# Which chunk of 64 tokens carries ScalarE's and VectorE's side work: pieces of the dense stages and of A's block diagonal given to other chunks

### Which function is being tuned?

```python
def step(S, inp):                       # per token, S is 64x64 for each head
    k_t, q_t, v_t, beta_t, a_t = inp
    S = S * a_t[..., None, None]
    kv_mem = jnp.einsum('bhd,bhde->bhe', k_t, S)
    delta = (v_t - kv_mem) * beta_t
    S = S + k_t[..., :, None] * delta[..., None, :]
    return S, jnp.einsum('bhd,bhde->bhe', q_t, S)
...
ctx = _rmsnorm(ys, norm_w) * silu(gate)
attn = ctx @ Wo.T + bo
...
def _mx_quantize(t, eps=1e-30):         # blocks of 32 features
    scales = jnp.maximum(jnp.max(jnp.abs(blocks), axis=-1) / 7.5, eps)
    return _nearest_on_grid(blocks / scales[..., None], _GRID), scales
...
x = x + _layernorm(attn(_layernorm(x)))
x = x + _layernorm(ffn(_layernorm(x)))  # ffn: xd @ wd.T + bias, both quantized
```

### Which lines change?

No work is added or left out. ScalarE's blocks of A move between chunks (`BLOCKS`; before, 2 blocks in each of the chunks 0 to 3 and 3, 3, 2 in the chunks 4 to 6): in even windows most go to the chunks 3 and 7, in odd windows to 0 to 2 and 7. TensorE's eight transposes ahead of each dense layer (slots 4 and 11), before 2, 2 and 4 in the three parts of the slot, are 4, 4 and 0, so none stands behind the wait of `take_off` for the next chunk. The statistics of the second norm go from slot 14 to slot 0 of the next pair, with their root from ScalarE's slot 14 to its slot 1; the roots of slots 4 and 11 to 5 and 12; the norms of slots 5 and 12 to 6 and 13; the residual from slot 13 to 14. Of the two passes in `magic`, the first goes from slot 8 to slot 7.

```diff
@@ TensorE
-            if n1 == 8:
+            if n0 < n1 == 8:
                 mm.then_inc(*tick(*key))
...
-                    turn_post(s_cx, *((0, 2), (2, 4), (4, 8))[part], ("ctf", p))
+                    turn_post(s_cx, *((0, 4), (4, 8), (8, 8))[part], ("ctf", p))
...
-                    turn_post(s_cx, *((0, 2), (2, 4), (4, 8))[part], ("xdf", p))
+                    turn_post(s_cx, *((0, 4), (4, 8), (8, 8))[part], ("xdf", p))
@@ ScalarE
+        BLOCKS = (((0, 2), (2, 2), (2, 3), (3, 8), (0, 1), (1, 3), (3, 3), (3, 8)),
+                  ((0, 3), (3, 6), (6, 8), (8, 8), (0, 2), (2, 2), (2, 4), (4, 8)))
...
+            if 2 <= q <= NPAIR + 1 and slot == 1:
+                rstd("fst", 94, "frs", q - 2)
...
-                if slot == 4:
+                if slot == 5:
                     rstd("gst", 62, "grs", q - 3)
-                if slot == 5:
+                if slot == 6:
                     e.wait_ge(*at("gnm", q - 3))
                     e.activation(out=s_ff[:], in_=s_ff[:], func=AF.Identity, scale=s_sm[:, 62:63],
...
-                if slot == 11:
+                if slot == 12:
                     rstd("ost", 78, "ors", p)
-                if slot == 12:
+                if slot == 13:
                     e.wait_ge(*at("onm", p))
                     e.activation(out=s_yb[:], in_=s_yb[:], func=AF.Identity, scale=s_sm[:, 78:79],
                                  bias=s_sm[:, 79:80]).then_inc(*tick("ao", p))
-                if slot == 14:
-                    rstd("fst", 94, "frs", p)
...
-                    if c < 4:
-                        expand(w, 1, 2 * c, 2 * c + 2)
-                    if c > 3 and w + 1 < NW:
-                        expand(w + 1, 0, *((0, 3), (3, 6), (6, 8))[c - 4])
...
+                half = 1 if c < 4 else 0
+                if half or w + 1 < NW:
+                    expand(w if half else w + 1, half, *BLOCKS[w % 2][c])
                 post(q, slot)
@@ VectorE
+        def exponent(dst, src):
+
+            return own(e.tensor_scalar(out=dst.bitcast(I32), in0=src.bitcast(I32), scalar1=0x7F800000,
+                                       scalar2=0x00400000, op0=ALU.bitwise_and, op1=ALU.bitwise_or))
+
+        def magic(dst, d):
+
             e.wait_ge(*d)
             return e.tensor_scalar(out=dst, in0=dst, scalar1=1.5, scalar2=MAGIC, op0=ALU.max,
                                    op1=ALU.mult)
...
                 if slot == 0:
+                    e.wait_ge(*at("x1", p))
+                    xr = s_xr[:, (p % 2) * D:(p % 2 + 1) * D]
+                    stats(80, (xr[:, 0:512], xr[:, 512:1024]), "fst", p)
+                if slot == 2:
                     shift(94, "frs", "fnm", p)
...
-                if slot == 8:
+                if slot == 7:
                     e.wait_ge(*at("pv", p))
                     if p >= 1:
                         e.wait_ge(*at("pr", (p - 1, 1)))
-                    magic(s_mg[:], s_ya[:]).then_inc(*tick("mg", p))
+                    exps[0] = exponent(s_mg[:], s_ya[:])
+                if slot == 8:
+                    magic(s_mg[:], exps[0]).then_inc(*tick("mg", p))
...
-                if slot == 5:
+                if slot == 6:
                     shift(62, "grs", "gnm", p)
...
-                if slot == 12:
+                if slot == 13:
                     shift(78, "ors", "onm", p)
-                if slot == 13:
+                if slot == 14:
                     e.wait_ge(*at("ao", p))
                     e.wait_ge(*at("lx%d" % b, p))
                     e.tensor_tensor(xr, xr, s_yb[:], ALU.add).then_inc(*tick("x1", p))
-                if slot == 14:
-                    e.wait_ge(*at("x1", p))
-                    stats(80, (s_xr[:, b * D:b * D + 512], s_xr[:, b * D + 512:(b + 1) * D]), "fst", p)
```

More of the change, by code:

```diff
@@ L1229, in expand @@
             b = w % 2
-            if hp0 == 0:
+            if hp0 == 0 < hp1:
                 e.wait_ge(*at("lad%d" % b, w))
@@ L1237, in expand @@
                 block = e.activation(out=bd[:, :, hp], in_=ad, func=AF.Copy, scale=s_hm[:, hp:hp + 1])
-            if hp1 == NP:
+            if hp0 < hp1 == NP:
                 block.then_inc(*tick("xb%d" % half, w))
+        BLOCKS = (((0, 2), (2, 2), (2, 3), (3, 8), (0, 1), (1, 3), (3, 3), (3, 8)),
+                  ((0, 3), (3, 6), (6, 8), (8, 8), (0, 2), (2, 2), (2, 4), (4, 8)))
         def rstd(src, lo, names, key):
@@ L1393, in weight_max @@
             e.reciprocal(s_fq[:, 64:96], s_fq[:, 32:64]).then_inc(*tick("fam", i))
-        def magic(dst, src):
-            d = own(e.tensor_scalar(out=dst.bitcast(I32), in0=src.bitcast(I32), scalar1=0x7F800000,
-                                    scalar2=0x00400000, op0=ALU.bitwise_and, op1=ALU.bitwise_or))
+        def exponent(dst, src):
+            return own(e.tensor_scalar(out=dst.bitcast(I32), in0=src.bitcast(I32), scalar1=0x7F800000,
+                                       scalar2=0x00400000, op0=ALU.bitwise_and, op1=ALU.bitwise_or))
+        def magic(dst, d):
             e.wait_ge(*d)
@@ L1404, in weight_magic @@
             e.wait_ge(*at("fv", i))
-            magic(s_fm[:], s_fv[:]).then_inc(*tick("fmg", i))
+            magic(s_fm[:], exponent(s_fm[:], s_fv[:])).then_inc(*tick("fmg", i))
         def weight_out(i):
@@ L1571, in shift @@
                             ).then_inc(*tick(name, p))
+        exps = [None]
         def post(q, slot):
```

### What did one profiled run look like?

How to read it: one execution, slowest core, us unless ns; L and a number is a source line. 1 busy time by engine, 2 the same in 40 slices (tenths; PEclk the granted TensorE clock), 3 DMA queues, 4 the chain that set the end, 5 groups by cost and what they waited for, 6 DMA issues and landing times.

```text
span 1618.4 us, 32688 instructions; the slowest of 8 cores (1598.6 to 1618.4 us)
## 1 busy us (share of the span) xinstructions
PE 1163.2 (72%) x9982; PEld 619.7 (38%) x10096; DVE 996.2 (62%) x2435; ACT 770.2 (48%) x2059; POOL 987.4 (61%) x882
## 2 busy tenths in 40 slices
PE   0568888888888427777777877777777767777752
PEld 0234444444444214444433433433443434334320
DVE  1335767776545114566777776777777777767752
ACT  0146565556566313345455455455454454554432
POOL 6123364355232394765797697797797797897522
PEclk9789999999999755658778688887868888879766
DMA  9935444434343689836666666666865775864000
GB/s 157 179 88 183 133 170 149 133 134 171 108 161 119 165 185 195 182 83 131 143 146 143 131 150 151 150 145 137 170 137 126 170 145 118 184 140 102 28 26 26
DMA packets 184690, 222.32 MB, mean 137 GB/s; under 512 B 86819, under 2 KB 107587, under 8 KB 184522
## 3 DMA queue, kind: packets, MB, share of 16 engines
q1 hardware_dynamic: 176570, 207.61, 52.5%
q0 software_dynamic: 7952, 12.62, 5.1%
HBM read 168.49 MB, written 63.96 MB: 144 GB/s over the span
## 4 chain that ended last, share of the span: by engine, by line
PE 41%; DVE 20%; issue 15%; POOL 9%; ACT 8%; DMA 4%; SPq 2%; another core or an unknown queue 1%; DVEq 0%; POOLq 0%; ACTq 0%
PE bank L739 11%; PE bank L921 6%; PE bank L1002 4%; PE bank L911 3%; DMA w_v<-Wv 3%; PE bank L944 2%; PE bank L900 2%; DVE p_ L1542 2%; POOL ya L687 2%; POOL ya L689 2%; DVE p_ L1552 2%; PE bank L884 2%; PE bank L974 2%; DVE p_ L1546 2%; DVE bank L1548 2%
## 5 line engine op out<-in xcount | busy, mean ns | idle before, releaser
L1542 DVE TENSOR_TENSOR p_<-tx_,bank 128x128 f32<-128x128 f32 x256 | 72.4, 283 | 253.2 <-PE bank L921 183.2
L921 PE MATMUL bank<-bd,utc 64*64 64x64 f32 (+3 forms) x1280 | 158.6, 330 | 83.1 <-ACT utc L1213 61.7
L1237 ACT ACTIVATE bd<-ad,hm 128x96 f32<-128x96 f32 (+1 forms) x512 | 187.0, 419 | 38.1 <-DMA sqk<-qm_ 38.1
L569 POOL TENSOR_TENSOR kd_<-kh_,gneg_ 128x1024 f32<-128x1024 bf16 x16 | 30.4, 1902 | 248.1 <-PE bank L765 194.9
L911 PE MATMUL bank<-idf,u_ 128*64 128x128 f32 x224 | 75.6, 338 | 138.5 <-ACT u_ L1223 75.1
L665 POOL TENSOR_TENSOR pd<-are,tx_ 128x512 f32<-128x512 f32 (+2 forms) x96 | 160.7, 1674 | 0.0
L921 PEld LDWEIGHTS bank<-bd,utc 128*64 128x64 f32 (+1 forms) x1280 | 86.2, 169 | 177.8 <-issue 174.2
L1213 ACT COPY utc<-bank 64x128 f32<-64x128 f32 x224 | 57.9, 259 | 200.9 <-PE bank L911 200.9
L1223 ACT COPY u_<-bank 128x32 f32<-128x32 f32 x224 | 40.6, 181 | 213.9 <-DVE p_ L1552 213.7
L944 PE MATMUL bank<-wo_,idb 128*128 128x512 bf16 x297 | 126.1, 489 | 2.0 <-issue 2.0
L911 PEld LDWEIGHTS bank<-idf,u_ 128*64 128x64 f32 x224 | 26.9, 120 | 210.3 <-issue 208.2
(11 more groups left out here) (196 smaller groups left out, 3094.9 us busy)
## 6 DMA issues: line engine op xcount, KB each, us to landing
are<-sdc SPq DMA_DIRECT2D x64, 1024.0 KB, 13.9
x_<-x SPq DMA_DIRECT2D x16, 512.0 KB, 6.5
sk<-k_ SPq DMA_DIRECT2D x16, 512.0 KB, 6.3
skt<-kt_ SPq DMA_DIRECT2D x16, 512.0 KB, 2.9
sqt<-qt_ SPq DMA_DIRECT2D x16, 512.0 KB, 3.6
sa<-am_ SPq DMA_DIRECT2D x16, 512.0 KB, 4.1
sqk<-qm_ SPq DMA_DIRECT2D x16, 512.0 KB, 5.3
lkt<-skt SPq DMA_DIRECT2D x32, 256.0 KB, 16.0
```

The source lines that it names most:

```text
L921: mm = e.matmul(r[h2 * 64:(h2 + 1) * 64, :, lo * 8:hi * 8], s_utc[0:k1, u0 + h2 * 64:u0 + (h2 + 1) * 64], bd[:, h2, :, (lo - 1) * 8:(hi - ...
L1237: block = e.activation(out=bd[:, :, hp], in_=ad, func=AF.Copy, scale=s_hm[:, hp:hp + 1])
L1542: first = e.tensor_tensor(p1, sq4(t3, 0), row4(r3[:, :, 0:4]), ALU.mult)
```

### What were the times without the change?

| | |
|---|---|
| time, median of 3 runs | 1617.29 us (1611.43 to 1675.97) |
| profiled execution, own time | 1619.96 us |
| its span | 1618.4 us (cores 1598.6 to 1618.4) |
| PE busy | 1163.2 us (72%) |
| DVE busy | 996.2 us (62%) |
| POOL busy | 987.4 us (61%) |
| ACT busy | 770.2 us (48%) |
| chain of waits by engine | PE 41%, DVE 20%, issue 15%, POOL 9%, ACT 8%, DMA 4% |

### What happened to the run time?

New time over old: 1.0062, so slower.

The change made the kernel slightly slower: 1622.86 us (median of five runs, 1621.95 to 1625.02) against 1613.3 us for the kernel before beside it, a ratio of 1.0062 with a 95% interval of 1.0042 to 1.0082.

The account below looks back on a forecast made before the run. The prediction took the serial chain of chunks to bound the kernel from 590 us on; 1.1 us from slots 8 to 15 and 0.45 from 0 to 7 made 1.55 a pair, 21 us over some 13.5 pairs: 1596 us, between 1580 and 1611.

Parts of the forecast that it names:

- chunk 12 lost 1.35 us: Chunk 12: ScalarE's late copy of the result, held by transposes behind the next chunk's wait, would come 1.35 us earlier.
- chunk 13 0.35: Chunk 13: shorter ScalarE pieces would gain 0.35 us.
- chunk 5 would gain some 0.75 us: Chunk 5: one block instead of three and the root moved away would give back some 0.75 us.
- the second norm's statistics, put into slot 0: Slot 0: the statistics overfill a gap of 1.1 us and cost chunk 1 about 0.3 us.
- GpSimd would take part of the gain: Before chunk 0: GpSimd's inverses have 0.35 us spare, so slots 8 to 15 shrink by about 1.1 us, not 1.9.
- 1.1 was allowed for: Slots 8 to 15: could shrink by about 1.1 us a pair, not 1.9, because of GpSimd's inverses.
- 0.75 being reckoned: Slot 7: moving VectorE's first rounding pass, 0.68 us, there brings the start of GpSimd's inverses about 0.75 us forward.
- slots 0 to 7 by 0.45: First half of a pair, slots 0 to 7: could shrink by 0.45 us.
- the moved pieces were reckoned to cost nothing: Off the chain: the moves cost nothing, as ScalarE idles over 4 us in each closing chunk, where the blocks go.
- The way to a slower kernel that was named: GpSimd's inverses stretch 1 us beside moved VectorE work and slot 0's statistics delay chunk 1 more: about 1625 us.
- the 1625 us it named: Whole kernel: the time if each pair waits for its inverses; slower by over 2% was given 0.03.

### Why was the prediction wrong?

The forecast was 1596 us, 1.55 us less for each of some 13.5 pairs of windows; measured was a loss of 9.6 us, from 1613.3 to 1622.86. A pair has 16 chunks; its first half is the chunks 0 to 7, its second half 8 to 15, and lengths are means over the pairs 3 to 14 on core 4 where nothing else is said.

The main cause: the change made the second half of each pair faster than GpSimd, and the wait that this put ahead of the next pair's chunk 0 cost TensorE its clock, so that the first half of the pair got 1.55 us longer (29.72 to 31.27) while the second got only 0.76 shorter (30.04 to 29.28). With eight useless multiplications put into that wait, and nothing else changed, the kernel took 1607.96 us, 14.9 less than without them, and the first half fell to 29.43 us. With TensorE's eight transposes in chunk 11, to which chunk 12 owed its gain, put back to 2, 2 and 4, the wait went in nearly all pairs and the time fell to 1606.44 us.

- That chunk 12 lost 1.35 us to transposes which stood behind the next chunk's wait, and chunk 13 0.35 to ScalarE's pieces, was right as a mechanism and too small: they fell from 4.50 to 2.71 and from 3.51 to 2.76 us. TensorE's clock rose in them too, from 0.68 and 0.56 to 0.96 and 0.95.
- That chunk 5 would gain some 0.75 us held, 0.63. That the second norm's statistics, put into slot 0, would cost about 0.3 held roughly: chunk 0 went from 2.76 to 2.95 us, and to 2.89 in the run with the transposes put back.
- That GpSimd would take part of the gain, since its inverses had only 0.35 us to spare, was right: VectorE waited for them 13 times, 46.3 us in all, and the second half shrank by 0.76 us where 1.1 was allowed for. Moving the first rounding pass brought the rounding 0.80 us nearer to the start of chunk 8, 0.75 being reckoned (one pair of each kernel). The wait came out longer than reckoned because chunks 12 and 13 gained more, and because VectorE's scaling of the state in chunk 15 took 0.78 us in the mean instead of 1.96.
- The step that failed is the first half's gain, "slots 0 to 7 by 0.45": the halves were added as if they were independent. The wait at the seam (from chunk 15 to the next pair's chunk 0) was priced as the gain that it takes back and no more. In fact TensorE idled 2.13 to 4.04 us ahead of chunk 0, where it had idled at most 0.86, its granted clock went from 1.00 in chunk 15 to 0.52 in chunk 1, and chunks 1, 2 and 3 went from 3.12, 2.88 and 3.21 to 3.99, 3.24 and 3.65 us. Since the rounding in chunk 8 comes after that half, GpSimd's next inverses start later by as much, and the pair grows.
- The 0.45 was also too large by itself. Where chunk 1 kept its clock, the first half took 29.18 us in the run with the transposes put back (74 pairs on eight cores) and 29.34 in the kernel before (87 pairs), 0.16 less. Chunk 5 gained 0.68 there and chunk 0 lost 0.20, but chunks 4 and 7, where the moved pieces were reckoned to cost nothing, lost 0.14 and 0.23. No run separates which piece did that.
- The way to a slower kernel that was named, GpSimd's inverses stretched by the moved VectorE work, is not what happened: from the rounding to the end of the inverses GpSimd took 26.6 us before and 26.7 after. The statistics in chunk 0, the other half of it, cost no more than was reckoned. That the 1625 us it named lie near the measured time is luck.

The trace held the warning. In the kernel before, three of twelve pairs ran chunk 0 at half clock (1.2 GHz); one of them took 13.40 us for chunks 0 to 3, where a pair that came at full clock took 11.19.

The Trainium skill (TensorE: Matmul & The Clock Gate, "HAM oscillation — how this bites in real kernels") describes a loop in which the wait between bursts of multiplications puts the array back to half rate, so that each burst starts slow. This case's trace agrees, with 0.50 in chunk 1 behind the wait and 1.00 in chunk 15 ahead of it in one pair of the changed kernel.

What stays open: with GpSimd's second rounding pass cut to 32 columns the kernel before became 21.5 us faster, of which its waits for GpSimd account for a part only. The wait for GpSimd is also not all that lowers the clock: in the changed kernel with the same cut, 16 of 51 pairs without it had a chunk 1 below 0.95 of full clock, and in the kernel before 9 of 96. Nor does the idle time alone decide: with the eight multiplications ahead of it TensorE still idled 2.13 us ahead of chunk 0 in one pair, and its clock stayed at 1.00 in chunks 0 and 1.

### What carries over to other kernels?

Before a stretch is shortened, look at which other engine must be done at its end and how much time it has to spare: a gain beyond that slack turns into a wait there, and here a gain of 1.6 us in one chunk was worth nothing in its own half of the pair. Price such a wait by what it does to TensorE's clock behind it as well: look in the traces for the same stretch at full and at half clock, since the difference (here about 2 us for four chunks) is what is at stake. Where a wait can't be removed, TensorE can be kept busy through it, which here bought back 15 us with work that nobody needs.

### What did the runs show of the hardware that was not expected?

A kernel with 8 more multiplications in each of 15 pairs ran 14.9 us faster, because the ones behind them then ran at 2.4 instead of 1.2 GHz (0.81 us for three dense ones, against 1.49).

VectorE's elementwise operations with two inputs in SBUF vary up to threefold with what GpSimd does at the time. The scaling of the state, 128x512, took 0.68 us at its shortest and 2.15 us in the median of the kernel before; after the change the median was 0.99, since it fell elsewhere in GpSimd's row of operations, and the 128x1024 product of the gate went from a median of 1.78 to 2.55 us. The rows show a wait behind this and not a slower rate: on core 4 of the kernel before, all 4 scalings that began with GpSimd idle took 0.68 us, and of the 27 that began while it was at work 26 ended 0.54 to 0.56 us behind the end of its operation. One that began at 1070.52, 0.44 us into a GpSimd product of 2.05, took 2.15 us. So moving work in time changes the lengths of operations that were not touched. The Trainium skill (GPSIMD Engine Reference, "1. Specifications") says that GpSimd shares its SBUF interfaces with VectorE and contends with operations of two SBUF inputs; the trace agrees: one such residual addition of 128x1024 on VectorE took 2.61 us beside a running GpSimd product and 1.21 us at its shortest.
